# One state in four: dBx scaled by ScalarE and transposed, in place of a select and a matrix product

**Trace summary.** The page is one execution under the profiler, slowest core; times in us unless marked ns, Lnnn a source line. Parts: engine busy times, 40 slices in busy tenths (PEclk is TensorE's granted clock), DMA queues, the critical chain, the costliest instruction groups (busy, mean ns, idle before and its releaser), DMA issues.

```text
span 656.0 us, 11013 instructions
## 1 busy us (share of the span) xinstructions
PE 603.3 (92%) x4272; PEld 503.5 (77%) x4272; DVE 472.2 (72%) x705; ACT 381.4 (58%) x645; POOL 488.8 (75%) x362
## 2 busy tenths in 40 slices
PE   6799999999999999999999999999997899889164
PEld 3468887987888887978798888979797789786143
DVE  3499878678569866897669856896669856992833
ACT  2666464846584748747584848656693547234242
POOL 1266878687769975998869975997869977995433
PEclk9899999999999999999999999999999999999597
DMA  3612311222104210332022210321021211000000
GB/s 93 247 43 68 94 68 65 84 83 79 65 19 145 81 65 16 107 105 87 28 80 85 81 65 18 138 90 65 17 83 64 81 65 33 1 1 17 0 16 16
DMA packets 24546, 43.65 MB, mean 67 GB/s; under 512 B 5570, under 2 KB 19374, under 8 KB 20398
## 3 DMA queue, kind: packets, MB, share of 16 engines
q1 hardware_dynamic: 24494, 42.96, 19.5%
HBM read 40.58 MB, written 2.37 MB: 65 GB/s over the span
## 4 chain that ended last, share of the span: by engine, by line
PE 67%; POOL 13%; issue 8%; DVE 7%; DMA 3%; ACT 2%; SPq 0%; POOLq 0%; ACTq 0%; DVEq 0%
PE dbx_ps L1349 25%; PE y_ps L1372 10%; POOL hc L487 6%; PE f_ps L1268 5%; PE gr_ps L1421 4%; PE f_ps L1451 2%; DVE hs L991 2%; PE y_ps L1365 2%; POOL ff_h L531 2%; PE f_ps L1314 2%; DMA dt_dram<-dt_tok 1%; PE f_ps L1303 1%; PE gr_ps L1402 1%; DMA dt_rep<-dt_dram 1%; PE gr_ps L1389 1%
## 5 line engine op out<-in xcount | busy, mean ns | idle before, releaser
L487 POOL TENSOR_TENSOR hc<-hs,C_rep 128x1024 f32<-128x1024 f32 x128 | 303.3, 2372 | 94.9 <-DVE hs L991 56.7
L1349 PEld LDWEIGHTS dbx_ps<-sel_B,x_tok 128*128 128x128 f32 x2048 | 254.9, 192 | 62.8 <-issue 35.6
L1349 PE MATMUL dbx_ps<-sel_B,x_tok 128*128 128x128 f32 x2048 | 275.7, 278 | 11.1 <-DVE hs L991 9.7
L991 DVE TENSOR_TENSOR_SCAN hs<-dA,h_last,dbx_ps 128x512 f32<-128x512 f32 x128 | 162.6, 1273 | 65.5 <-PE dbx_ps L1349 62.4
L991 DVE TENSOR_TENSOR_SCAN hs<-dA,dbx_ps 128x512 f32<-128x512 f32 x128 | 155.2, 1214 | 64.1 <-PE dbx_ps L1349 61.4
L692 ACT ACTIVATE dA<-dt_rep,A_neg 128x512 f32<-128x512 f32 x256 | 172.4, 715 | 48.7 <-DVE hs L991 28.0
L1372 PE MATMUL y_ps<-ident,hc 128*128 128x128 f32 x1024 | 145.8, 273 | 0.2 <-POOL hc L487 0.2
L1372 PEld LDWEIGHTS y_ps<-ident,hc 128*128 128x128 f32 x1024 | 118.6, 141 | 1.3 <-POOL hc L487 0.6
L476 POOL TENSOR_SCALAR_AFFINE_SELECT sel_B<-Bdt_tok 128x2048 f32<-128x2048 f32 x32 | 65.1, 2036 | 0.1
L1268 PE MATMUL f_ps<-xT,conv_wT 128*128 128x512 f32 x112 | 57.9, 603 | 0.0
L732 ACT ACTIVATE ff_q<-gr_ps 128x352 f32<-128x352 f32 x24 | 11.1, 463 | 52.6 <-PE gr_ps L1421 52.6
(11 more groups left out here) (239 smaller groups left out, 738.7 us busy)
## 6 DMA issues: line engine op xcount, KB each, us to landing
C_rep<-C_dram SPq DMA_DIRECT2D x32, 1024.0 KB, 4.7
x_front<-in_L_attn_x_dram SPq DMA_DIRECT2D x8, 256.0 KB, 2.8
x_epi<-in_L_attn_x_dram SPq DMA_DIRECT2D x8, 256.0 KB, 2.9
dt_rep<-dt_dram SPq DMA_DIRECT2D x7, 256.0 KB, 4.9
out_dram<-out_sb SPq DMA_DIRECT2D x7, 256.0 KB, 2.3
hs<-in_L_attn_in_proj_w_dram SPq DMA_DIRECT2D x1, 256.0 KB, 2.9
C_dram<-ssm_rows SPq DMA_DIRECT2D x8, 32.0 KB, 2.6
out_dram<-out_sb SPq DMA_DIRECT2D x2, 128.0 KB, 1.8
```

Source lines behind the costliest of these rows:

```text
L487: G.tensor_tensor(hc[:, j % HC_RING, :, :], hs[:, j % H_RING, :].rearrange("p (m t) -> p m t", m=BLKS), C_rep[:, n:n + 1, :].broadcast_to( ...
L991: V.tensor_tensor_scan(h, dA[:, j % DA_RING, m, :], dbx_ps[:, m, :], first, ALU.mult, ALU.add)\
L1349: last = T.matmul(dbx_ps[:, m, c * P:(c + 1) * P], x_tok[:, g % 2, c, m * P:(m + 1) * P], sel_B[:, j // GROUP % SEL_RING, n % GROUP * CH + ...
```

**Timings so far.**

| What | TensorE | VectorE | ScalarE | GpSimd |
|---|---|---|---|---|
| busy over the span, us | 603.3 | 472.2 | 381.4 | 488.8 |
| busy from 306 to 384 us (about one half), us of 78 | 78.00 | 56.23 | 50.08 | 62.61 |
| busy from 540 to 600 us, us of 60 | 54.75 | 47.35 | 26.59 | 50.04 |
| share of the chain that ended last | 67% | 7% | 2% | 13% |

**Computes.**

```python
def step(h, ts):
    dt, B_t, C_t, x_t = ts
    dA = jnp.exp(A[None] * dt[:, :, None])
    dBx = dt[:, :, None] * B_t[:, None, :] * x_t[:, :, None]
    h = dA * h + dBx
    y = jnp.einsum('bdn,bn->bd', h, C_t) + D * x_t
    return (h, y)
```

**Modification.** The select is made for the first three states of a group only. For the fourth, ScalarE multiplies `x_tok` by dt*B, one chunk of 128 tokens at a time (128x256), in token layout, in slots 1 to 4 of each eight; TensorE turns the result by transposes.

```diff
+    SELECTED = GROUP - 1
...
-        sel_B = sb("sel_B", [P, SEL_RING, GROUP * CH, P])
+        sel_B = sb("sel_B", [P, SEL_RING, SELECTED * CH, P])
+        dbx_tok = sb("dbx_tok", [P, CH, DI])
...
-                    pool.wait_ge(dbx_placed, 2 * GROUP * (turn - SEL_RING + 1))
-                b = Bdt_tok[:, g % 2, GROUP * q:GROUP * (q + 1), :].rearrange("p n c -> p (n c)")
-                G.affine_select(out=sel_B[:, turn % SEL_RING, :, :], in_=b.unsqueeze(2).broadcast_to([P, GROUP * CH, P]),
-                                compare_op=ALU.is_equal, fill=0.0, base=0, pattern=[[0, GROUP * CH], [-1, P]],
+                    pool.wait_ge(dbx_placed, 2 * (GROUP * (turn - SEL_RING) + SELECTED))
+                b = Bdt_tok[:, g % 2, GROUP * q:GROUP * q + SELECTED, :].rearrange("p n c -> p (n c)")
+                G.affine_select(out=sel_B[:, turn % SEL_RING, :, :],
+                                in_=b.unsqueeze(2).broadcast_to([P, SELECTED * CH, P]),
+                                compare_op=ALU.is_equal, fill=0.0, base=0, pattern=[[0, SELECTED * CH], [-1, P]],
                                 channel_multiplier=1).then_inc(sel_ready, 1)
...
+            def dbx_by_token(g, q, c):
+
+                n = GROUP * q + SELECTED
+                if c == 0:
+                    act.wait_ge(Bdt_ready, g + 1)
+                    if q == 0:
+                        act.wait_ge(x_tok_ready, 2 * (g + 1))
+                    if N * g + n >= GROUP:
+                        act.wait_ge(dbx_placed, 2 * (N * g + n - GROUP + 1))
+                last = A.activation(dbx_tok[:, c, :], x_tok[:, g % 2, c, :], ACT.Copy,
+                                    scale=Bdt_tok[:, g % 2, n, c:c + 1])
+                if c == CH - 1:
+                    last.then_inc(dbx_tok_ready, 1)
...
                     if ahead is not None:
                         exp_dA(ahead, m)
+                    if g is not None and u % (2 * GROUP) in (1, 2, 3, 4):
+                        dbx_by_token(g, u // (2 * GROUP), u % (2 * GROUP) - 1)
...
+                if n % GROUP == SELECTED:
+                    pe.wait_ge(dbx_tok_ready, j // GROUP + 1)
                 for c in range(CH):
-                    last = T.matmul(dbx_ps[:, m, c * P:(c + 1) * P], x_tok[:, g % 2, c, m * P:(m + 1) * P],
-                                    sel_B[:, j // GROUP % SEL_RING, n % GROUP * CH + c, :], start=True, stop=True)
+                    if n % GROUP == SELECTED:
+                        last = T.transpose(dbx_ps[:, m, c * P:(c + 1) * P], dbx_tok[:, c, m * P:(m + 1) * P], ident[:, :])
+                    else:
+                        last = T.matmul(dbx_ps[:, m, c * P:(c + 1) * P], x_tok[:, g % 2, c, m * P:(m + 1) * P],
+                                        sel_B[:, j // GROUP % SEL_RING, n % GROUP * CH + c, :], start=True, stop=True)
                 last.then_inc(dbx_placed, 1)
```

More of the change, by code:

```diff
@@ L239, in mamba_fp4_ffn_kernel @@
         sel_ready = sem("sel_ready")
+        dbx_tok_ready = sem("dbx_tok_ready")
         dbx_placed = sem("dbx_placed")
```

**Outcome.** Run time went down by 2.3%.

With the change the kernel takes 642.84 us (median of 5 runs, 640.72 to 644.32) against 658.01 us before (5 runs, 656.99 to 659.66): a ratio of 0.9768, 95% interval 0.9744 to 0.9792, so 15 us faster. The profiled execution, the fastest of the five, took 640.72 us; its span is 639.0 us.

A forecast was written before the change was run, and what follows sets the result against it. The prediction took TensorE to bound the kernel, its instructions summing to the time between 307 and 382 us. It summed 657.4 - 29 + 10 = 638 us and said 637 us, range 629 to 647.

The forecast's parts named there:

- TensorE saves 0.45 us at each of 64 placements, 29 us.: Fourth state, 32 groups, two blocks: 64 of 256 placements go from 0.89 to 0.44 us, 29 us off TensorE.
- All of the 29 us is kept but for a stall in slots 12 to 15 and the end of the kernel, since in the chain of waits every piece is TensorE.: Between 307 and 382 us the chain is all TensorE, so time is its instructions' sum; 29 us less, 10 given back.
- ScalarE's chunks cost 0.45 to 0.5 us each, 60 us in all.: ScalarE's 128 activations of 128x256: 0.45 to 0.5 us each, some 60 us on top of 381 busy.
- The chunks at slots 9 to 12 make ScalarE late, and TensorE stalls in slots 12 to 15 of six or seven halves, 6 to 10 us.: Second group's chunks delay the first x_tok drain 1.5 to 2 us; TensorE stalls 1 to 1.5 us per half, 6 to 10.
- Otherwise ScalarE's new work falls into its waits and costs nothing.: Most of ScalarE's some 60 us of new work falls into its waits for scans and gate_up, at no cost.
- GpSimd seldom holds TensorE, so its shorter selects count nothing.: GpSimd's selects shrink by a quarter, about 0.5 us in each of 32; counted as nothing for the kernel.
- The last half and the tail give back 2 us.: In the last half and the tail, where TensorE is not always the bound, another 2 us or so is given back.

**Why the prediction was right, and where its terms were off.**

The forecast was 637 us, from 629 to 647, faster; 642.84 us was measured. The direction and the mechanism held: TensorE bound the kernel, and the change takes instructions from it. That is the main cause of the outcome: a quarter of the placements of dBx are four transposes, 0.44 us, in place of four products, 0.89 us. With ScalarE's new work and the shorter selects kept but products put back for the transposes, the kernel took 659.56 us, 16.7 us more than the change. The 15 us gained were 5 short of the forecast's 20. (A half is 512 tokens, worked in 32 slots; a chunk is one of ScalarE's new multiplications.)

*TensorE saves 0.45 us at each of 64 placements, 29 us.* Right as a price: in groups of eight slots where nothing else holds TensorE, 0.91 us was gained for two placements, and TensorE's busy time fell by 26.5 us.

*All of the 29 us is kept but for a stall in slots 12 to 15 and the end of the kernel, since in the chain of waits every piece is TensorE.* This is the step that failed. The chain was that of the kernel before, and the forecast put at nothing what a faster TensorE would run into. In slots 24 to 31 of the third to sixth half it meets a chain that had been nearly as long as its own work: GpSimd's products with C from slot 11 on, the softplus behind them, 13 us of DMA for dt, and ScalarE, held by dt, with drains to do that TensorE wants. That takes back 2.7 us, 1.2 at slot 27 and 1.5 at slot 29. Sending dt out earlier took the change from 642.84 to 638.25 us, 4.6 us by the medians and 2.8 to 3.4 us between executions at the same mean granted clock; in the trace both slots have their time back. The same move left the kernel before where it was (658.5 us, ratio 1.0008, 0.9996 to 1.0021).

*ScalarE's chunks cost 0.45 to 0.5 us each, 60 us in all.* Right: 498 ns each, 63.4 us in all. The Trainium skill, "ScalarE: Activation LUTs", section "What ACT_TABLE_LOAD costs", gives 186 ns and 0.833 ns per element, and some 93 ns for a scale read from a tile; for 256 elements that is an estimate of 492 ns, and this trace agrees.

*The chunks at slots 9 to 12 make ScalarE late, and TensorE stalls in slots 12 to 15 of six or seven halves, 6 to 10 us.* Right in place and at the lower edge in size, wrong in the tile named: the forecast had TensorE wait for the drain of x_tok, but it waits for the chunk itself at slot 14, 4.6 us in six halves, and slots 8 to 15 of these halves gain nothing, 5.8 us short of their 0.91 each (six times 0.91, and a further loss of 0.36 in all). With ScalarE's multiplications left out, these slots gained their 0.91 us in full, but the kernel took 639.07 us, only 3.8 us less than the change: part of it was lost again in later slots.

*Otherwise ScalarE's new work falls into its waits and costs nothing.* Wrong at one place: when dt has come late, three chunks stand ahead of the drain that TensorE wants in slot 29. That is the 1.5 us named above, and it goes both with the chunks left out and with dt earlier. The wait at slot 27 is not the chunks': it grew from 1.8 to 2.5 us without them.

*GpSimd seldom holds TensorE, so its shorter selects count nothing.* Too little: with the selects alone shortened the kernel took 654.16 us, 3.7 us less, of which 1.7 us are left between executions at the same mean granted clock (0.975).

*The last half and the tail give back 2 us.* Too little: slots 16 to 31 of the last two halves gained 0.6 us of 3.6. TensorE waited for VectorE's scans in these halves already before the change (9.2 us), and for 11.2 us after it; that the scans are the cause is read from the traces, no run tests it.

Between the first and the last placement the trace gains 15.8 us of the 29.1 (32 groups of 0.91): 5.8 us are missing behind the late chunk, 2.7 behind dt, 3.0 at the end, mostly behind the scans, and 1.8 in other places, nearly all in the first two halves. There the gains cannot be read half by half, for TensorE's granted clock was 0.5 (its level of 1.2 GHz) for 3.4 us in both traces, before from 29.0 us, in the first half, and after from 100.7 us, in the second.

The losses do not add. With dt sent out earlier and ScalarE's work left out together the kernel took 638.75 us, as with either alone (638.25 and 639.07): behind both stands GpSimd, which works without a gap from slot 12 to slot 17, with the softplus now ahead of a product with C that TensorE waits for, 0.9 us or more in each of five halves.

**What to carry to other kernels.**

When one engine bounds a kernel in every piece of the chain of waits, the price of what is taken from it can be read from the chain, but not how far it is kept: follow the next longest chain through the same stretch, with its DMA, and compare the two lengths. A wait of another engine that costs next to nothing before (17.7 us of ScalarE for dt) can be the new bound after, so the same repair was worth nothing in one kernel and 3 to 4.6 us in the other. Two losses found in one trace need not add: try them together before counting on the sum.

**What the runs showed of the hardware that was not expected.**

- A transpose of 128x128 float32 through the identity is one record of TensorE, a float32 product of the same shape is two: four transposes take 0.44 us in the chain, four products 0.89 us, at a granted clock of 1.00 in that stretch. The Trainium skill, "FP8 and Floating Point Precision", section "TensorE Precision Notes", says that a true float32 product makes 4 passes through the array; what lies inside one record no run here shows.
- Storing dt, 2 KB as single float32 values from 128 partitions, takes longer than a large load: 8.64 us from the engine's last write to its landing in the change's chain, against 4.67 us for the 256 KB that spread it again (medians of the seven in that trace: 9.4 and 4.6 us). With the 1 MB load of C behind it instead of ahead of it, the store still took 7.1 us (336.01 to 343.16 us, the issue of the next transfer).
- A select's time grows with its elements: 2036 ns for 128x2048, 1582 ns for 128x1536.
